# FIR phase of a fused 16-sequence kernel: first exponential, matrix loads, loads of v and the store of the FIR's output in another order

**Profiler page.** How to read it: one execution, slowest core, us unless ns; L and a number is a source line. 1 busy time by engine, 2 the same in 40 slices (tenths; PEclk the granted TensorE clock), 3 DMA queues, 4 the chain that set the end, 5 groups by cost and what they waited for, 6 DMA issues and landing times. The chain is left out here.

```text
span 1913.6 us, 47775 instructions
## 1 busy us (share of the span) xinstructions
PE 1128.7 (59%) x17255; PEld 912.1 (48%) x17255; DVE 1284.9 (67%) x3145; ACT 676.6 (35%) x1459; POOL 1000.6 (52%) x1183
## 2 busy tenths in 40 slices
PE   5777740143570666712333335599999567777785
PEld 4565530143460455612323324499999424444453
DVE  5777756999771344439778779745555568888884
ACT  4545430011240222211221110045555236666686
POOL 5575747888000000025334325688888588888841
PEclk8767665555895555556556567799999769888898
DMA  5232369984698866051200040022222111111100
GB/s 164 94 132 99 132 117 165 203 192 143 160 204 197 179 136 135 27 168 46 88 22 0 22 125 18 9 67 72 70 71 71 43 35 27 40 35 35 35 19 22
DMA packets 326183, 173.15 MB, mean 90 GB/s; under 512 B 205584, under 2 KB 284432, under 8 KB 325888
## 3 DMA queue, kind: packets, MB, share of 16 engines
q1 hardware_dynamic: 283136, 130.16, 27.9%
q10 hardware_dynamic: 34464, 23.57, 5.0%
q0 software_dynamic: 8416, 17.25, 3.4%
HBM read 102.17 MB, written 68.75 MB: 89 GB/s over the span
## 5 line engine op out<-in xcount | busy, mean ns | idle before, releaser
L1393 DVE TENSOR_TENSOR ex_hid<-ex_hp,ex_b 128x512 f32<-128x512 f32 x135 | 93.4, 692 | 96.7 <-PE ex_hp L1443 96.7
L1542 POOL DMA_INDIRECT tl_yk<-scratch_ys,slots x128 | 134.6, 1051 | 36.1 <-issue 35.5
L1370 POOL DMA_INDIRECT ex_xin<-scratch_c,row_of x135 | 131.8, 976 | 33.2 <-issue 32.5
L1443 PE MATMUL ex_hp<-ex_xT,ex_w1s 128*128 128x128 f32 x1080 | 145.2, 278 | 4.8 <-POOL ex_w1s L1377 4.3
L1452 PE MATMUL ex_yp<-ex_w,ex_hT 128*128 x1080 | 143.8, 276 | 0.6 <-ACT ex_hT L1420 0.6
L1443 PEld LDWEIGHTS ex_hp<-ex_xT,ex_w1s 128*128 128x128 f32 x1080 | 133.8, 195 | 5.3 <-issue 5.3
L1452 PEld LDWEIGHTS ex_yp<-ex_w,ex_hT 128*128 128x128 f32 x1080 | 132.1, 193 | 1.1 <-issue 1.1
L1420 ACT ACTIVATE ex_hT<-ex_hid 128x512 f32<-128x512 f32 x135 | 85.2, 631 | 131.2 <-DVE ex_hid L1393 131.2
L741 PE MATMUL fi_WP<-x_rows 32*32 32x32 f32 x2048 | 40.0, 228 | 152.9 <-DMA x_rows<-scratch_kb 142.0
L1023 POOL MEMSET ao_mhalf<- 128x16 f32 x1 | 0.1, 116 | 223.8 <-POOLq L779 223.8
L1162 PE MATMUL ao_tp<-ident,ao_c 128*128 128x128 f32 x128 | 32.5, 417 | 138.6 <-DVE ao_c L102 138.6
(11 more groups left out here) (322 smaller groups left out, 3640.7 us busy)
## 6 DMA issues: line engine op xcount, KB each, us to landing
fi_toep<-in_fir_pad SPq DMA_DIRECT2D x32, 384.0 KB, 5.0
scratch_ys<-ex_ys SPq DMA_DIRECT2D x135, 64.0 KB
fi_vwin<-scratch_v SPq DMA_DIRECT2D x16, 512.0 KB, 10.6
scratch_v<-di_vt SPq DMA_DIRECT2D x16, 256.0 KB, 2.2
scratch_vb<-di_vb SPq DMA_DIRECT2D x16, 256.0 KB, 2.1
scratch_k<-di_kt SPq DMA_DIRECT2D x16, 256.0 KB, 2.4
scratch_kb<-di_kb SPq DMA_DIRECT2D x16, 256.0 KB, 2.8
scratch_qT<-di_kq SPq DMA_DIRECT2D x16, 256.0 KB, 3.2
```

What stands on the lines that cost most here:

```text
L1370: pool.indirect_dma_start(out=xin[j % DEEP][:, :], out_offset=None, in_=tokens, in_offset=bass.IndirectOffsetOnAxis(ap=res["row_of"][:, j: ...
L1393: dve.tensor_tensor(hid[i % 2][:, :, :], h_ps[i % 2][:, :, :], by_channel, ALU.add).then_inc(hid_ready, 1)
L1443: ins = pe.matmul(h_ps[i % 2][:, f, :], w1s[i % 2][:, f * P:(f + 1) * P], xT[i % 2][:, :], start=True, stop=True)
L1542: pool.indirect_dma_start(out=yk[b % 2][:, n, t, :], out_offset=None, in_=scr["ys"], in_offset=bass.IndirectOffsetOnAxis(ap=res["slots"][: ...
```

**Old kernel.**

| what | value |
|---|---|
| time, median of 3 runs | 1917.96 us |
| the profiled execution's own time | 1915.48 us |
| its span | 1913.6 us |
| busy in the span: PE, DVE, ACT, POOL | 59%, 67%, 35%, 52% |
| `fir_and_inverses` in the span | about 276 to 597 us |
| `delta_rule`, its first loads | from 597.6 us |

**Task.**

```python
v_direct = _short_conv(hidden_states @ Wv.T, conv_v).reshape(b, l, H, DV)
...
# delta rule, chunks of 32 tokens
A = jnp.where(tri_strict, -(kbc @ jnp.swapaxes(kc, -1, -2)), 0.0)
T = solve_triangular(eye - A, eye, lower=True)
u = T @ vc
w = T @ kbc
# then a scan over the chunks with q, k, u, w
...
local_s = _fir(v_direct, fir_s)    # 3 taps
local_m = _fir(v_direct, fir_m)    # 15 taps
local_l = _fir(v_direct, fir_l)    # 63 taps
logits = jnp.einsum('bld,hpd->blhp', hidden_states, gate_w) + gate_b
probs = jax.nn.softmax(logits / temp, -1)
probs = probs * (1.0 - 5.0 * eps) + eps
o = probs[..., 0:1] * local_s + probs[..., 1:2] * local_m + probs[..., 2:3] * local_l \
    + probs[..., 3:4] * delta_out + probs[..., 4:5] * v_direct
```

**Patch.** Four things change. ScalarE no longer issues the first two groups of GpSimd's matrices; SyncE does, in turn with VectorE's. So the exponential of the gates is the first thing that ScalarE does in this phase. The 16 loads of v's rows and the first four Toeplitz loads move from behind the first matrices to behind the loads of sequences 0 to 3. The output tile of the FIR outlives the phase, and its store is issued in `delta_rule`, behind the loads of that phase's first four sequences; its completion is awaited at the end of `delta_rule`.

```diff
@@ fir_and_inverses
-        oc = sb("oc", [P, WIN, D])
+        oc = res["ofir"]
@@ block.sync
-            matrices(sp, "dve", 0)
-            matrices(sp, "dve", 1)
-            for b in range(BATCH):
-                sp.dma_start(vwin[:, b, :, :], bass.AP(tensor=scr["v"].tensor, offset=b * (SEQ + WIN) * D,
-                                                       ap=[[D, P], [WIN * D, NWIN], [1, D]])).then_inc(win_in, 16)
-            for n in range(TB):
-                toeplitz(n)
+            for k in range(2):
+                matrices(sp, "dve", k)
+                matrices(sp, "pool", k)
             for r in range(3):
                 if r + 2 < SHARE:
                     matrices(sp, "pool", r + 2)
                     matrices(sp, "dve", r + 2)
                 for s in range(4 * r, 4 * r + 4):
                     prep_loads(s)
+                if r == 0:
+                    for b in range(BATCH):
+                        sp.dma_start(vwin[:, b, :, :], bass.AP(tensor=scr["v"].tensor, offset=b * (SEQ + WIN) * D,
+                                                               ap=[[D, P], [WIN * D, NWIN], [1, D]])).then_inc(win_in, 16)
+                    for n in range(TB):
+                        toeplitz(n)
             prep_loads(12)
             prep_loads(13)
             for n in range(TB, D // GC):
                 if n in (4 * TB, 5 * TB):
                     prep_loads(14 + n // TB - 4)
                 toeplitz(n)
-            sp.wait_ge(fir_summed, D // GC)
-            sp.dma_start(scr["ofir"].rearrange("b (j t) d -> (b j) t d", t=WIN), oc[:, :, :]).then_inc(oc_out, 16)
-            sp.wait_ge(oc_out, 16)
@@ block.scalar
-            matrices(act_e, "pool", 0)
-            matrices(act_e, "pool", 1)
             act_e.wait_ge(sub, 1)
             act_e.activation(PR[:, :, :], L[:, :, :], ACT.Exp).then_inc(exps, 1)
@@ delta_rule, block.sync
+                if g == 0:
+                    sp.dma_start(scr["ofir"].rearrange("b (j t) d -> (b j) t d", t=WIN), res["ofir"][:, :, :]).then_inc(ofir_out, 16)
                 if g == 1:
                     sp.dma_start(res["x"][:, 0:TPS * LENT, :], x[0:LENT, :, :].rearrange("b (t p) d -> p (b t) d", p=P)).then_inc(x_again, 16)
             sp.wait_ge(x_again, 16)
+            sp.wait_ge(ofir_out, 16)
@@ build
-            with nc.sbuf_tensor("logits", [P, NT, H * NGATE], FP32) as res["logits"]:
-                delta_inputs(nc, w["x"], w, scr, res)
-                fir_and_inverses(nc, w, scr, res)
-            delta_rule(nc, w["x"], scr, res)
+            with nc.sbuf_tensor("ofir", [P, WIN, D], FP32) as res["ofir"]:
+                with nc.sbuf_tensor("logits", [P, NT, H * NGATE], FP32) as res["logits"]:
+                    delta_inputs(nc, w["x"], w, scr, res)
+                    fir_and_inverses(nc, w, scr, res)
+                delta_rule(nc, w["x"], scr, res)
```

More of the change, by code:

```diff
@@ L498, in fir_and_inverses @@
         down, fir_summed = sem("down"), sem("fir_summed")
-        vst_ready, fir_done, fir_read, exps, prb, pw_out, pw_in, oc_out = (
-            sem(n) for n in ("vst_ready", "fir_done", "fir_read", "exps", "prb", "pw_out", "pw_in", "oc_out"))
+        vst_ready, fir_done, fir_read, exps, prb, pw_out, pw_in = (
+            sem(n) for n in ("vst_ready", "fir_done", "fir_read", "exps", "prb", "pw_out", "pw_in"))
         mats_in = {e: [sem(f"mats_in_{e}{m}") for m in range(2)] for e in ("pool", "dve")}
@@ L798, in delta_rule @@
         main_in = [sem("main_in0"), sem("main_in1")]
-        x_again = sem("x_again")
+        x_again, ofir_out = sem("x_again"), sem("ofir_out")
         ws_done, ua_ready, qs_ready, s_done, s_ready, o_done, o_ready = (
```

**Effect.** Change in run time: -0.32%.

The changed kernel takes 1913.70 us, the median of 16 runs (1910.65 to 1917.75), beside 1919.55 us of the kernel before (16 runs, 1916.71 to 1923.98). The ratio is 0.9968 with a 95% interval from 0.9960 to 0.9977: about 6 us faster, between 4.4 and 7.7. Forecast were 14 us.

A forecast was written before the change was run, and what follows sets the result against it. Bound by VectorE's softmax and inversions and SyncE's queue of u and w loads, meeting at the first FIR product; then VectorE's FIR work and output store. 5 + 11 - 2 = 14 us gained: 1904 us, between 1895 and 1914.

The forecast's parts named there:

- 11 us for the store: End of the FIR phase: the output store, issued at 583.26 us and 11.1 us to land, leaves it; 11 us gained.
- 2 us off: Delta rule: the store's 4 MB delay the second group's loads, which seem to arrive just in time; 2 us lost.
- the store's part: Store moved from the FIR's end into the delta rule: 11 us gained there, 2 us lost through second-group loads.
- The gain ahead of the FIR: Before the first FIR product: exponential and VectorE's inversions about 16.5 us earlier, 5 us reaching the product, rest lost to SyncE's order.
- 5 us gained: First FIR product: at about 483 us instead of 488.08, after two more rounds of about 28 us each.
- GpSimd's first matrices: Start of the phase, loads issued by SyncE instead of ScalarE: they should arrive about when they did before.

**Why the prediction was wrong.**

**The main cause: a store taken off the path was not free beneath the work.** The prediction counted 11 us for the store that leaves the end of the FIR phase and took 2 us off, for second-group loads that come late. That step failed. The 11 us came: from the last FIR sum to the first load of the delta rule there were 14.4 us before (583.24 to 597.62) and 3.4 after (579.91 to 583.26). But the overlap costs 4 to 5 us instead of 2, and by another way. The first 15 steps of the delta rule (a step is one chunk of 32 tokens, from one copy of the state S to the next) take 54.9 us in the changed kernel against 50.4 before; with the store part alone 54.8; with the store put back at the end of the FIR 49.8; with the store moved behind the last four sequences' loads 49.3, and there the last steps take 52.1 instead of 47; with two stores 59.5. The second group's loads never ended a wait of TensorE. What grew are TensorE's waits for which the profile names no releaser: those of 1 us or more in the 15 steps add up to 9.7 to 10.7 us without a store there, 13.4 to 14.2 with one and 18.9 with two. In all eight traces each such wait of the delta rule, 143 of them, ends 1.2 to 2.0 us after a packet of 16 KB of the queue marked "instruction" has landed, and the second of these packets starts 8.1 to 8.3 us after the first copy of S without a store in flight, 11.6 to 11.9 with one and 13.4 with two. So the store makes these packets late, and TensorE with them. That they hold TensorE's own instructions is read from this match in time, and that they wait because the same transfer engines carry the store is argued; no run separates it.

The runs that took the change apart say the same of the sizes. With only the store moved the kernel gained 4.4 us (1914.77 beside 1919.14, interval 3 to 8), where 11 less 2 were forecast. With only the order of loads and the exponential changed it gained 2.5 us (1916.67, not clear of the interval), where 5 were forecast. Of the 8 us that were missing from the forecast 14, the store's part therefore has somewhat more than half.

**The gain ahead of the FIR: size near, reading of it incomplete.** The prediction had the exponential 16.5 us earlier (it came 17.6 earlier), of which 5 us would reach the first FIR product, because SyncE's queue puts the loads of v in front of rounds two and three. The first product came 6.1 us earlier, the loads of v took 32.5 us where 32 were forecast, and the next round began at 422.6 us where 426 were. With the loads of v put back ahead of round one the last eviction of u and w came at 457.1 us instead of 479.1, the first product waited for VectorE again, and the kernel took 1906.3 us instead of 1913.7: moving them cost 6 to 7 us. What was missed is what became of VectorE's lead. Its inversions gained 20.3 us at their start and kept 11.8 at their end, since they took 182.0 us instead of 173.5. Now they run in step with GpSimd's, which end at about the same time; before, GpSimd ended at 478 us and left VectorE alone for its last 8 us. That the two slow each other is argued from the traces, and no run changed it alone: a product of 128x31 took VectorE 0.69 us at 313.60 us, beside a GpSimd operation of 128x255 that ran until 314.22, and 0.20 us at 485.42 us with GpSimd done. The Trainium skill, page "SBUF — State Buffer", section "SBUF: two separate sides", says that a VectorE operation with two inputs in SBUF and a GpSimd operation that reads SBUF take the shared port pair as a lock for a whole instruction. The trace agrees with that rule, with these 0.69 and 0.20 us.

**"5 us gained" was taken at the FIR's first product and not at its end.** Only 3.3 us were left there (583.24 to 579.91): the loads of sequences 12 and 13 stand before the fifth filter in SyncE's queue. Before the change they were issued at 480.7 to 486.7 us, while the FIR's first products had yet to come; after it they end at 490.2 us, when the FIR already runs, so that the fifth filter is issued 8.2 us after the FIR's first product instead of 2.9, and TensorE waits 5.39 us. With the next four filters ahead of them this wait was gone and the FIR took 91.8 us instead of 94.9; the kernel took 1910.1 us, which the noise does not separate from 1913.7.

**The steps that held.** GpSimd's first matrices came no later from SyncE's queue: its first product starts at 290.48 us, before at 293.39. The two queues together had needed 22.5 us to issue 32 loads, the one needs 25.5 us. The Trainium skill, page "DMA: Bandwidth & Descriptors", section "Issuing engines are not separate DMA queues", says that issuing from several engines saves only the issuing time; by that rule the trace agrees, with these two starts.

**The sum.** In the two traces: 3.3 us at the FIR's end, plus 11.0 for the store, less 0.5 in the first loads of the delta rule, less 4.5 in its first 15 steps, less 3.4 in its last 44, leaves 5.9 at the last copy of S. The cause of the 3.4 us stays open. The last 44 steps took 138.1 us before and 139.9 to 144.3 in all other kernels, also with the store put back (141.5), so they are not the store's. TensorE's waits without a releaser make up most of them: 24.0 us before and 27.0 in the changed kernel. The profiled execution of before was itself 4 us under its median, so part of this can be chance. Further on, the stretch from the end of the delta rule to the first gathered rows of the experts took between 411.8 and 415.4 us in the eight traces, 412.3 before and 415.4 in the changed kernel, also unexplained; with it the two traces end only 2.6 us apart. That the medians differ by 5.85 us, as the traces do at the last copy, is therefore luck and no check of this sum. The range of 1895 to 1914 us just holds the median of 1913.7 us, but less than half of the forecast gain came.

**What to carry to other kernels.**

A transfer that is moved from the path to beneath a phase costs what that phase pays for traffic: look for waits of its engines that grow while the transfer engines are busy, and test the place by moving the transfer again. An engine that becomes free earlier gains only what the queue in program order behind it lets through: here loads that nothing needed yet stood before two rounds that were needed, and the loads of two later sequences before the filter that the next product wanted. Take a gain at the end of the stage, not at its first operation, and don't carry the duration of an engine's work over when its neighbour's work moves beside it.

**What the runs showed of the hardware.**

- One 4 MB store from SBUF to HBM, 11.1 us to land with nothing else in flight, takes 4 to 5 us from a chain of small matmuls that uses none of its data, and two take 9 to 10 (49.3 to 50.4 us for 15 steps without, 53.7 to 54.9 with one, 59.5 with two).
- TensorE's waits without a shown releaser in the delta rule, those of 1 us or more, all end 1.2 to 2.0 us after a 16 KB packet of the queue marked "instruction" has landed (143 waits in eight traces), and data traffic delays these packets: the second after the first copy of S starts at 8.1 to 8.3 us without a store in flight, at 11.6 to 11.9 with one, at 13.4 with two.
- A single wait of this sort differs by microseconds between kernels: the one before the same eight products (dr_SP x8 in the first group) took 3.73 us before, 0.71 in the changed kernel and 4.56 with the store moved to the end.
- Two sets of inversions in step on VectorE and GpSimd took 45.1 to 45.8 us a group on VectorE in the changed kernel; out of step they took 43.6 to 44.6 before, and 41.5 where GpSimd had ended 8 us earlier.
